# Early requests and a new order of the first spread in an FFN with low-rank adapters, one NeuronCore

## The chip, the core and the metric

The kernel runs on one core of a Trainium2 chip. The metric is the device time of one execution in microseconds (us). TensorE does the matrix products, VectorE and ScalarE the elementwise work, GpSimd (POOL) some of it; SyncE (SP), ScalarE and POOL each issue DMAs on a queue of their own. PEld is TensorE's loading of weights.

## The reference

128 batches of 32 tokens, width 512. Each batch has an adapter (ids 3 to 7 of 8), a pair of matrices A and B of rank 16. The adapter's output goes through a gated FFN of inner width 1376, whose weights are integers with one scale per row, and is added to x.

```python
B_sel, A_sel = B[adapter_ids], A[adapter_ids]
Bx  = einsum('bni,bri->bnr', x, B_sel)
c   = einsum('bnr,bor->bno', Bx, A_sel)
gate = c @ (gate_w * gate_s).T
up   = c @ (up_w * up_s).T
out  = x + (silu(gate) * up) @ (down_w * down_s).T
```

## The kernel before

The product of A with the gate and up weights is formed once: ag = A^T W for all 8 adapters (128 = 8 x 16 rows) and 2752 columns, in six chunks n = 0 to 5 (ag_products(n), L689; gate and up alternate, widths 512, 512, 512, 512, 352, 352), scaled per column on VectorE (ag_stage, L551) and split into a high part (ScalarE, ag_high) and a low part (POOL, ag_low). After that a token needs only u = B x, then u times ag.

The 128 batches are sorted by adapter on the chip (products of one-hot rows, take_order, find_routes), and worked through in 16 groups g of 8 batches (256 tokens). A group has at most two adapters in nearly all cases. For each group: load_x(g) brings its 8 batches (8 DMAs of 64 KB, rows of 512 bytes) into one of six slots of x_ring; x_high on ScalarE and x_low on POOL split it; down_ranks(g) forms u; mask_u, um_high, um_low mask and split it; spread_u (with the constant selector `spread`) arranges it into w; gate_up(g, c), c = 0 to 5, forms gate and up of one sixth of the inner width, take_gate the silu (ScalarE), make_h the product (VectorE), split_high and split_low its two halves; down(g-1, ...) is spread over the steps of group g in SLICES; finish_y adds to x.

Group 0, the first spread, is different: it uses all adapters at once (um and ag_hi, ag_lo, four products for each block), interleaved with the six ag_products. Group 1 already uses ag_cur[1], the rows of its own two adapters. These get there through DRAM: store_ag(n) (L259) writes ag_hi and ag_lo of chunk n to ag_split, and first_ag(n) (L268) reads the two adapters' rows of chunk pair n back into ag_cur[1]; it waits until both chunks of the pair are stored. gate_up(1,0), gate_up(1,2) and gate_up(1,4) wait for first_ag(0), (1) and (2). For later groups copy_ag(g) on POOL's queue does the same in one go.

No scheduler sets the order: each engine's program is written out by hand with semaphores, and each engine runs its list in order. SP's list (L225 to L312) issues loads, stores and first_ag; a wait in it holds everything behind it.

Memory is shared in the start: x_ring's slot 1 first holds half of the first raw weights, slot 2 holds A and B, slots 3 to 5 hold the scales. So load_x(2) waits until A and B are split, and load_x(3) comes after the last use of the scales. POOL's list begins with the loads of the weights w1 to w5 (L318, one row of 8 KB or 5.6 KB for each partition) and of the down weights (L356).

Of the kernel before, what the change touches and what calls it, by code (L numbers as in the profile page):

```python
# [7 lines left out]
F32 = mybir.dt.float32  # L8
# [26 lines left out]
WARMUP = (3, 5, 2)  # L35
# [41 lines left out]
def program(nc, x, x_first, id_rows, lora_a, lora_b, w_gu, s_gu, w_down, s_down, spread_const, ag_split, out):  # L77
    with ExitStack() as ctx:
        def sb(name, shape, dt):
            return ctx.enter_context(nc.sbuf_tensor(name, shape, dt))  # L80
# [9 lines left out]
        ones_row = sb("ones_row", [1, P], BF16)  # L90
# [22 lines left out]
        scales = xr[:, 3 * XW:3 * XW + AGW]  # L113
# [28 lines left out]
        ag_ps = [bank[4], bank[5]]  # L142
        row_ps, wide_ps, sort_ps = bank[7][:, 0:2 * P + PER], bank[6][:, 0:P + 4], bank[7]
# [12 lines left out]
        routes_ready = sem("routes_ready")  # L156
        ag_ready, ag_scaled, ag_hi_ready, ag_lo_ready = sem("ag_ready"), sem("ag_scaled"), sem("ag_hi_ready"), sem("ag_lo_ready")
# [68 lines left out]
        def _(sp):  # L226
            sp.dma_start(rows_raw, id_rows).then_inc(rows_in, 16)
            sp.dma_start(w_raw[0], w_gu[:, 0:2 * CW]).then_inc(raw_in[0], 16)
# [41 lines left out]
            load_scales(0)  # L270
            sp.wait_ge(b_in, 16)
            load_scales(1)
# [105 lines left out]
        def _(act):  # L378
# [4 lines left out]
            act.dma_start(w_raw[1], w_gu[:, 2 * CW:4 * CW]).then_inc(raw_in[1], 16)  # L383
# [40 lines left out]
            copy(gt(0)[:, 2 * CW:4 * CW], w_raw[1]).then_inc(raw_cast[1], 1)  # L424
            x_high(0)
# [13 lines left out]
            x_high(1)  # L439
            take_gate(0, 2)  # L440
            split_high(0, 2)
            ag_high(5)
            take_gate(0, 3)
            split_high(0, 3)
            um_high(1)
            x_high(2)
            take_gate(0, 4)
            split_high(0, 4)
            w_high(1)
# [3 lines left out]
            for g in range(1, NG):  # L453
                for c in range(NS):
# [6 lines left out]
                    if c == 1 and g + 2 < NG:  # L461
                        x_high(g + 2)
# [12 lines left out]
        def _(dve):  # L475
# [7 lines left out]
            nc.vector.memset(ones_row[:, :], 1.0)  # L483
            nc.vector.memset(warm[:, :], 0.0).then_inc(warm_ready, 1)
# [61 lines left out]
            def ag_stage(n):  # L546
                width = w_width(n)
                dve.wait_ge(scales_in[n // 2], 16)
# [47 lines left out]
            split_b()  # L596
            find_masks()
# [4 lines left out]
            take_consts()  # L602
# [10 lines left out]
            split_low(0, 3)  # L613
            mask_u(1)
            um_low(1)
            make_h(0, 4)
            split_low(0, 4)
            w_low(1)
# [26 lines left out]
        def _(pe):  # L645
# [12 lines left out]
            def widen_rows():  # L658
# [11 lines left out]
                last.then_inc(rows_wide, 1)  # L670

# [50 lines left out]
            def gate_up(g, c, route):  # L722
# [24 lines left out]
                if g == 0:  # L747
                    pe.wait_ge(um_split, 1)
                    pe.wait_ge(ag_lo_ready, 2 * (c // 2 + 1))
                    any_adapters()  # L750
                    return
# [110 lines left out]
```

## Time and profile before

| | |
|---|---|
| three timed runs | 305.13, 305.94, 306.41 us (median 305.94) |
| the profiled execution | 305.57 us |
| its span in the profile | 303.9 us |
| TensorE busy | 267.7 us, 88% of the span |
| VectorE, ScalarE, POOL busy | 59%, 46%, 37% |
| moved by DMA | 53.81 MB |

The span is one execution, seen by the hardware profiler. Waits are put down to what ended them. A window row gives the stretch, its length, then the busy time of each engine with the number of instructions, the granted clock of TensorE (1.00 is 2.4 GHz, 0.50 is 1.2 GHz), the mean busy share of the 16 DMA engines and what they moved.

### The profile page before, as it was taken

The numbers are of one execution on the slowest core, as the hardware profiler recorded it, in microseconds if no ns is written. First come the engines' busy times: TensorE is split into PE (matmuls) and PEld (weight loads), VectorE is DVE, ScalarE is ACT, GpSimd is POOL, SyncE is SP. The second block draws the span as 40 slices with busy tenths as digits, with TensorE's granted clock in tenths as the row PEclk, the third lists the DMA queues.
The fourth block names the chain that finished last, engine by engine and source line by source line (L and its number), as shares of the span: only waits on it lengthen the run. The fifth ranks groups of instructions, "written<-read, shape, count | busy, mean of one in ns | idle before, by whom it ended". The sixth has DMA issues, their size and how long they took to land.

```text
span 303.9 us, 6599 instructions
## 1 busy us (share of the span) xinstructions
PE 267.7 (88%) x2062; PEld 256.3 (84%) x2062; DVE 180.4 (59%) x340; ACT 139.1 (46%) x250; POOL 111.8 (37%) x165
## 2 busy tenths in 40 slices
PE   6886087780699999999999999999999999999994
PEld 2575087780699999999999999999999999999993
DVE  4660234430667776767676867676767767686721
ACT  3320145310556555555555565645464646455500
POOL 5252063420626272727272635354453534200000
PEclk9999559795599999999999999999999999999999
DMA  7999844559484949597959595959687774641122
GB/s 261 407 406 390 225 132 149 134 158 196 128 216 115 218 127 221 119 220 162 224 132 235 142 212 134 218 152 207 146 199 167 179 162 118 156 103 38 37 74 65
DMA packets 45824, 53.81 MB, mean 177 GB/s; under 512 B 8305, under 2 KB 39794, under 8 KB 43602
## 3 DMA queue, kind: packets, MB, share of 16 engines
q0 software_dynamic: 4944, 29.17, 38.3%
q1 hardware_dynamic: 39682, 22.32, 28.2%
q10 hardware_dynamic: 1152, 1.70, 1.7%
q8 instruction: 29, 0.48, 0.7%
q14 instruction: 17, 0.14, 0.2%
HBM read 40.00 MB, written 11.21 MB: 168 GB/s over the span
## 4 chain that ended last, share of the span: by engine, by line
PE 75%; DMA 14%; SPq 6%; issue 2%; DVE 1%; ACT 1%; ACTq 0%; POOL 0%; DVEq 0%
PE bank L775 54%; PE bank L731 14%; DMA spread_const<-spread_dram 5%; PE bank L700 4%; DMA ag_split_dram<-ag_lo 4%; DMA x_ring<-lora_b_dram 4%; SPq L245 3%; SPq L268 2%; PE bank L719 1%; DMA x_ring<-x_in_dram 1%; PE bank L689 1%; SPq L259 1%; SPq L237 1%; PE bank L720 1%; DVE h L573 0%
## 5 line engine op out<-in xcount | busy, mean ns | idle before, releaser
L775 PE MATMUL bank<-h_split,down_t 128*128 128x256 f32 (+1 forms) x1408 | 190.8, 285 | 0.0
L775 PEld LDWEIGHTS bank<-h_split,down_t 128*128 128x128 f32 (+1 forms) x1408 | 178.2, 191 | 2.1 <-DVE x_ring L586 0.2
L380 ACT ACTIVATE h_split<-h 128x512 fp32r<-128x512 f32 (+2 forms) x97 | 58.4, 602 | 89.8 <-DVE h L573 87.9
L573 DVE TENSOR_TENSOR h<-silu,bank 128x512 f32<-128x512 f32 x96 | 61.4, 640 | 52.5 <-ACT silu L412 51.9
L578 DVE TENSOR_TENSOR h_split<-h,h_split 128x512 fp32r<-128x512 f32 x96 | 64.5, 671 | 34.6 <-ACT h_split L380 34.5
L325 POOL TENSOR_TENSOR xt_lo<-x_ring,xt_hi 128x256 fp32r<-128x256 f32 x60 | 48.6, 838 | 85.2 <-ACT xt_hi L380 85.2
L731 PE MATMUL bank<-w,ag_pair 128*128 128x256 f32 (+1 forms) x330 | 54.8, 285 | 13.4 <-DVE h L573 11.2
L412 ACT ACTIVATE silu<-bank 128x512 f32<-128x512 f32 x96 | 53.1, 553 | 28.2 <-PE bank L731 25.1
L731 PEld LDWEIGHTS bank<-w,ag_pair 128*128 128x128 f32 (+1 forms) x330 | 45.8, 190 | 13.8 <-issue 13.8
L352 POOL DMA_DIRECT2D ag_pair<-ag_split_dram x56 | 28.3, 505 | 35.7 <-PE bank L731 25.6
L586 DVE SCALAR_TENSOR_TENSOR x_ring<-bank,down_scale,x_ring 128x256 f32<-128x256 f32 x64 | 30.5, 476 | 8.4 <-PE bank L775 8.4
L380 ACT ACTIVATE xt_hi<-x_ring 128x1024 fp32r<-128x1024 f32 x16 | 16.8, 1048 | 16.1 <-DMA x_ring<-x_in_dram 13.4
L340 POOL DMA_DIRECT2D b_cur<-b_all x30 | 23.4, 782 | 0.1
L731 PE MATMUL bank<-um_lo,ag_lo 128*128 128x256 f32 (+1 forms) x22 | 7.0, 320 | 12.8 <-POOL ag_lo L330 11.4
L330 POOL TENSOR_TENSOR ag_lo<-ag,ag_hi 128x512 fp32r<-128x512 f32 (+1 forms) x6 | 7.1, 1184 | 25.4 <-ACT ag_hi L380 25.4
L731 PEld LDWEIGHTS bank<-um_lo,ag_lo 128*128 128x128 f32 (+1 forms) x22 | 4.7, 215 | 13.7 <-DVE h L573 11.7
L700 PE MATMUL bank<-xt_lo,b_cur 128*64 128x256 f32 x60 | 15.4, 288 | 0.0
L700 PE MATMUL bank<-xt_hi,b_cur 128*64 128x256 f32 x60 | 15.4, 288 | 0.0
L689 PE MATMUL bank<-h_split,a_lo 128*128 128x512 f32 (+1 forms) x24 | 10.7, 447 | 1.0 <-DMA h_split<-w_gu_dram 1.0
L689 PE MATMUL bank<-h_split,a_hi 128*128 128x512 f32 (+1 forms) x24 | 10.2, 425 | 0.0
L518 DVE CAST spread<-spread_const 64x128 fp32r<-64x128 bf16 x1 | 0.2, 218 | 14.2 <-DMA spread_const<-spread_dram 14.2
L700 PEld LDWEIGHTS bank<-xt_lo,b_cur 128*64 128x64 f32 x60 | 8.5, 141 | 0.0
(86 smaller groups left out, 145.4 us busy)
## 6 DMA issues: line engine op xcount, KB each, us to landing
ag_pair<-ag_split_dram POOLq DMA_DIRECT2D x56, 344.0 KB, 6.5
x_ring<-x_in_dram SPq DMA_DIRECT2D x120, 64.0 KB, 3.1
out_dram<-x_ring SPq DMA_DIRECT2D x120, 64.0 KB, 4.4
h_split<-w_gu_dram POOLq DMA_DIRECT2D x3, 1024.0 KB, 10.6
down_t<-w_down_dram POOLq DMA_DIRECT2D x4, 704.0 KB, 21.0
b_cur<-b_all POOLq DMA_DIRECT2D x30, 64.0 KB, 2.6
h_split<-w_gu_dram POOLq DMA_DIRECT2D x2, 704.0 KB, 15.8
x_ring<-s_gu_dram SPq DMA_DIRECT2D x2, 512.0 KB, 7.4
```

The lines of the kernel that those rows point to most:

```text
L325: last = nc.gpsimd.tensor_tensor(xt_lo[:, at], x_slot(g)[:, at], xt_hi[:, at], ALU.subtract)
L340: pool.dma_start(b_cur[:, g % 2, :, place * AR:(place + 1) * AR].bitcast(F32), b_all[:, :, :, :].rearrange("p c n q -> p c (n q)")[:, :, b ...
L352: pool.dma_start(ag_cur[g % 2][pair_rows(w_part, place), :].bitcast(F32), ag_split[bass.ds(a, 1)].rearrange("a q r f -> (a q r) f")).then_ ...
L380: return nc.scalar.activation(dst, src, ACT.Copy)
L412: nc.scalar.activation(used(silu, s % 2, c), used_ps(gate_ps[s % 2], c), ACT.Silu).then_inc(silu_ready, 1)
L573: nc.vector.tensor_tensor(used(h, s % 2, c), used(silu, s % 2, c), used_ps(up_ps[s % 2], c), ALU.mult).then_inc(h_ready, 1)
L578: nc.vector.tensor_tensor(split_part(g, 1, c), used(h, s % 2, c), split_part(g, 0, c), ALU.subtract).then_inc(lo_ready, 1)
L586: nc.vector.scalar_tensor_tensor(x_c, by_batch(y_ps[q % 2]), down_scale[:, c:c + 1], x_c, ALU.mult, ALU.add).then_inc(y_ready, 1)
L689: last = nc.tensor.matmul(ag_ps[n % 2][:, 0:width], part[:, c, :], weights[:, c, :], start=(c == 0 and part is a_lo), stop=(c == DC - 1 an ...
L700: last = nc.tensor.matmul(by_batch(u_ps[0:rows, :]), part[:, c, :], by_chunk(xp[:, :], c), start=(n == 0), stop=(n == len(terms) - 1))
L731: last = nc.tensor.matmul(dst[0:size, b * GT:(b + 1) * GT], part[:, col:col + size], rhs, start=(m == 0), stop=(m == len(terms) - 1))
L775: last = nc.tensor.matmul(y_ps[q % 2], down_t[0:size, c, n, :], h_split[0:size, g % 2, part, n, :], start=start, stop=stop)
```

## The change

- The spread selector (kb), B and down_scale are asked for at the start of SP's list, behind the first weights; B was on ScalarE's queue.
- The scales have their own memory. The first two chunks' scales come as one row of 4 KB and are put on all partitions by two products of a row of ones with that row (broadcast_scales), float32, into banks 2 and 3; ScalarE copies them out (scale_copy). They stand in place of the second and third batch of warm-up products. The next two chunks' scales are asked for on ScalarE's queue.
- The weights w1 to w5 lie in DRAM as four rows of 2 KB (1.4 KB for the last two) per partition, and POOL starts to ask for them when the ids are in instead of A.
- SP: x(2) goes ahead of the first stores, x(3) ahead of first_ag(0), the stores of chunks 4 and 5 ahead of first_ag(1).
- POOL: copy_b(1) ahead of ag_low(0). VectorE: the selector's cast ahead of find_masks, and smaller swaps. ScalarE: x_high(1) behind ag_high(5), um_high(1) ahead of split_high(0,3), w_high(1) ahead of split_high(0,4), and in the steady state x_high(g+2) after step 2 in place of step 1.

```diff
@@ sync @@
-            sp.dma_start(w_raw[0], w_gu[:, 0:2 * CW]).then_inc(raw_in[0], 16)
+            sp.dma_start(scales[0:1, 0:2 * CW], s_gu[:, 0:2 * CW]).then_inc(scales_in[0], 16)
+            sp.dma_start(w_raw[0], w_first[:, 0:2 * CW]).then_inc(raw_in[0], 16)
+            sp.dma_start(b_f, lora_b).then_inc(b_in, 16)
+            sp.dma_start(kb[:, :], spread_const).then_inc(consts_in, 16)
+            sp.dma_start(down_scale[:, :], s_down).then_inc(down_scale_in, 16)
...
-            load_scales(0)
-            sp.wait_ge(b_in, 16)
-            load_scales(1)
             sp.wait_ge(order_ready, 1)
             sp.wait_ge(raw_cast[0], 1)
             load_x(1)
             load_scales(2)
-            sp.dma_start(kb[:, :], spread_const).then_inc(consts_in, 16)
-            sp.dma_start(down_scale[:, :], s_down).then_inc(down_scale_in, 16)
             sp.wait_ge(routes_ready, 1)
...
-            store_ag(0)
-            store_ag(1)
             sp.wait_ge(a_split, 1)
             sp.wait_ge(b_split, 1)
             load_x(2)
+            store_ag(0)
+            store_ag(1)
+            load_x(3)
             first_ag(0)
             store_ag(2)
             store_ag(3)
-            first_ag(1)
             store_ag(4)
             store_ag(5)
+            first_ag(1)
             first_ag(2)
-            for g in range(3, X_RING):
+            for g in range(4, X_RING):
                 load_x(g)
@@ gpsimd @@
-            pool.wait_ge(a_in, 16)
+            pool.wait_ge(rows_in, 16)
             for n in range(1, 2 * NC):
-                pool.dma_start(gt(n), w_gu[:, w_offset(n):w_offset(n) + DC * w_width(n)]).then_inc(w_in[n], 16)
+                pool.dma_start(gt(n).rearrange("p (c f) -> p c f", c=DC), w_gu[n - 1].rearrange("c p f -> p c f")).then_inc(w_in[n], 16)
...
-            ag_low(0)
             pool.wait_ge(routes_ready, 1)
             copy_b(1)
+            ag_low(0)
@@ scalar @@
-            act.dma_start(b_f, lora_b).then_inc(b_in, 16)
+            act.dma_start(scales[:, 2 * CW:4 * CW], s_gu[:, 2 * CW:4 * CW].to_broadcast([P, 2 * CW])).then_inc(scales_in[1], 16)
...
+            def scale_copy(n):
+                act.wait_ge(bcast_ready, n + 1)
+                copy(scales[:, scale_columns(n)], scale_ps[n][:, 0:w_width(n)]).then_inc(scale_copied, 1)
...
-                    if c == 1 and g + 2 < NG:
+                    if c == 2 and g + 2 < NG:
                         x_high(g + 2)
@@ tensor @@
+            def broadcast_scales(n):
+                pe.wait_ge(scales_in[0], 16)
+                nc.tensor.matmul(scale_ps[n][:, 0:w_width(n)], ones_f[:, :], scales[0:1, scale_columns(n)],
+                                 start=True, stop=True).then_inc(bcast_ready, 1)
...
-            warm_up(WARMUP[0])
+            warm_up(WARMUP)
             widen_rows()
-            warm_up(WARMUP[1])
+            broadcast_scales(0)
+            broadcast_scales(1)
             sort_products()
-            warm_up(WARMUP[2])
```

SP's list in the first spread, before: the selector's load, the first stores, then x(2) (rows on x_in_dram stand for eight DMAs each), and first_ag(0).

```order
L245 DMA x_ring<-x_in_dram 128x128
L232 DMA x_ring<-s_gu_dram 128x704
L277 DMA spread_const<-spread_dram 64x128
...
L259 DMA ag_split_dram<-ag_hi 8x16x512 [waits ag_lo_ready,ag_hi_ready]
L259 DMA ag_split_dram<-ag_lo 8x16x512
...
L237 TENSOR_LOAD order [waits b_split,a_split]
...
L268 ISA [waits ag_stored0]
L268 DMA ag_pair<-ag_split_dram 32x2x512 x2
```

The same stretch of SP's list now:

```order
L238 DMA scales<-s_gu_dram 128x704
L215 TENSOR_LOAD routes [waits routes_ready]
...
L243 TENSOR_LOAD order [waits b_split,a_split]
...
L251 DMA x_ring<-x_in_dram 128x128
L265 DMA ag_split_dram<-ag_hi 8x16x512 [waits ag_lo_ready,ag_hi_ready]
L265 DMA ag_split_dram<-ag_lo 8x16x512
...
L243 TENSOR_LOAD order
...
L274 ISA [waits ag_stored0]
L274 DMA ag_pair<-ag_split_dram 32x2x512 x2
```

The selector's load has gone from here to the start; x(2) stands ahead of the stores, and x(3) (the second load of `order`) between the stores and first_ag(0).

ScalarE's list around steps 2 and 3 of the first spread, before (silu is take_gate, h_split is split_high, xt_hi is x_high):

```order
L380 ACTIVATE xt_hi<-x_ring 128x1024 [waits u_ready,x_loaded1]
L412 ACTIVATE silu<-bank0 128x512 [waits h_ready,gu_ready]
L380 ACTIVATE h_split<-h 128x512 [waits h_ready]
L380 ACTIVATE ag_hi<-ag 128x352 [waits ag_scaled]
L412 ACTIVATE silu<-bank2 128x512 [waits h_ready,gu_ready]
```

And now:

```order
L418 ACTIVATE silu<-bank0 128x512 [waits h_ready,gu_ready]
L382 ACTIVATE h_split<-h 128x512 [waits h_ready]
L382 ACTIVATE ag_hi<-ag 128x352 [waits ag_scaled]
L382 ACTIVATE xt_hi<-x_ring 128x1024 [waits u_ready,x_loaded1]
L418 ACTIVATE silu<-bank2 128x512 [waits h_ready,gu_ready]
```

x_high(1) has moved from ahead of take_gate(0,2) to behind ag_high(5).

## Rows read from the trace of the kernel before

**Rows 1.** The page, its first line: span and instructions.

```profile
span 303.9 us, 6599 instructions
```

**Rows 2.** Waits, 0 to 115 us: us in total, times, longest.

```profile
DVE spread L518 <- DMA spread_const<-spread_dram: 14.2, 1, 14.2
ACT xt_hi L380 <- DMA x_ring<-x_in_dram: 13.4, 1, 13.4
PE bank L731 <- POOL ag_lo L330: 11.4, 1, 11.4
PE bank L731 <- DVE h L573: 11.2, 1, 11.2
```

**Rows 3.** The chain that ended last, 30 to 90 us: start, us, what.

```profile
46.76 6.72 DMA ag_split_dram<-ag_lo
...
58.66 4.89 DMA ag_split_dram<-ag_lo
```

**Rows 4.** Timeline: start, us, engine, line, operation, count, idle before and releaser.

```profile
41.07 2.80 POOL L325 TENSOR_TENSOR xt_lo<-x_ring,xt_hi 128x256 fp32r<-128x256 f32 x4
...
55.08 1.06 PE L731 MATMUL bank<-w,ag_pair 128*128 128x256 f32 x4 [2.22 <-DVE w L567]
...
78.67 1.21 PE L731 MATMUL bank<-w,ag_pair 128*128 128x256 f32 x4 [11.19 <-DVE h L573]
...
84.71 0.64 PE L731 MATMUL bank<-w,ag_pair 128*128 128x256 f32 x4
...
90.78 1.04 ACT L380 ACTIVATE xt_hi<-x_ring 128x1024 fp32r<-128x1024 f32 x1
...
94.51 0.67 DVE L573 TENSOR_TENSOR h<-silu,bank 128x512 f32<-128x512 f32 x1
...
95.32 0.64 PE L731 MATMUL bank<-w,ag_pair 128*128 128x256 f32 x4
...
97.46 0.40 PE L731 MATMUL bank<-w,ag_pair 128*96 128x256 f32 x2
...
99.38 0.64 PE L731 MATMUL bank<-w,ag_pair 128*128 128x256 f32 x4
```

**Rows 5.** Timeline of SP's issues: start, us, transfer, count.

```profile
15.23 4.05 SPq L245 DMA_DIRECT2D x_ring<-x_in_dram  x8
...
31.04 1.09 SPq L259 DMA_DIRECT2D ag_split_dram<-ag_lo  x1
...
41.08 3.34 SPq L268 DMA_DIRECT2D ag_pair<-ag_split_dram  x4
44.52 0.70 SPq L259 DMA_DIRECT2D ag_split_dram<-ag_hi  x1
...
63.72 3.06 SPq L268 DMA_DIRECT2D ag_pair<-ag_split_dram  x4
```

**Rows 6.** Issues of x(1), x(2), first_ag(2)'s last: KB each, us to landing.

```profile
x_ring<-x_in_dram SPq DMA_DIRECT2D x8, 64.0 KB, 13.7
...
x_ring<-x_in_dram SPq DMA_DIRECT2D x8, 64.0 KB, 2.7
...
ag_pair<-ag_split_dram SPq DMA_DIRECT2D x2, 88.0 KB, 8.3
```

**Rows 7.** Windows: stretch, length, engines, clock, DMA share, GB/s.

```profile
2.00:30.00 28.00, 21.65 (x110) 15.44 (x108) 13.02 (x33) 7.47 (x11) 11.90 (x16) 1.00 1.06 392
...
31.00:32.00 1.00, 0.00 (x0) 0.00 (x0) 0.00 (x0) 0.00 (x0) 0.00 (x0) 0.69 1.18 160
...
34.00:36.00 2.00, 0.00 (x0) 0.00 (x0) 0.37 (x2) 0.00 (x0) 0.00 (x0) 0.50 0.52 202
...
45.00:52.00 7.00, 5.70 (x47) 5.39 (x46) 3.26 (x6) 3.48 (x6) 1.26 (x2) 1.00 0.53 171
```

**Rows 8.** Timeline of the start: warm-up products, cast of the first weights.

```profile
4.09 2.31 PE L656 MATMUL bank<-warm 128*128 128x512 bf16 x5
...
6.97 0.84 DVE L591 CAST h_split<-x_ring 128x1024 fp32r<-128x1024 int32 x1
```

More of the change, by code:

```diff
@@ L34 @@
 AGW = 2 * F
-WARMUP = (3, 5, 2)
+WARMUP = 3
 X_RING = 6
@@ L74, in w_offset, with program @@
     return sum(DC * w_width(m) for m in range(n))
-def program(nc, x, x_first, id_rows, lora_a, lora_b, w_gu, s_gu, w_down, s_down, spread_const, ag_split, out):
+def program(nc, x, x_first, id_rows, lora_a, lora_b, w_first, w_gu, s_gu, w_down, s_down, spread_const, ag_split, out):
     with ExitStack() as ctx:
@@ L112, in program @@
         b_f = xr[:, 2 * XW + DC * P:2 * XW + 2 * DC * P]
-        scales = xr[:, 3 * XW:3 * XW + AGW]
+        scales = sb("scales", [P, AGW], F32)
         ag = sb("ag", [P, 2, CW], F32)
@@ L382, in _ @@
             act.dma_start(a_f, lora_a).then_inc(a_in, 16)
-            act.dma_start(w_raw[1], w_gu[:, 2 * CW:4 * CW]).then_inc(raw_in[1], 16)
+            act.dma_start(w_raw[1], w_first[:, 2 * CW:4 * CW]).then_inc(raw_in[1], 16)
             act.dma_start(x_slot(0), x_first).then_inc(x_loaded[0], 16)
-            act.dma_start(b_f, lora_b).then_inc(b_in, 16)
+            act.dma_start(scales[:, 2 * CW:4 * CW], s_gu[:, 2 * CW:4 * CW].to_broadcast([P, 2 * CW])).then_inc(scales_in[1], 16)
             act.wait_ge(warm_ready, 1)
             nc.scalar.activation(table_scratch[:, :], warm[:, 0:1], ACT.Silu).then_inc(table_in, 1)
+            def scale_copy(n):
+                act.wait_ge(bcast_ready, n + 1)
+                copy(scales[:, scale_columns(n)], scale_ps[n][:, 0:w_width(n)]).then_inc(scale_copied, 1)
             def ag_high(n):
@@ L424, in _ @@
             copy(gt(0)[:, 2 * CW:4 * CW], w_raw[1]).then_inc(raw_cast[1], 1)
+            scale_copy(0)
+            scale_copy(1)
             x_high(0)
@@ L438, in _ @@
             ag_high(4)
-            x_high(1)
             take_gate(0, 2)
@@ L442, in _ @@
             ag_high(5)
+            x_high(1)
             take_gate(0, 3)
+            x_high(2)
+            um_high(1)
             split_high(0, 3)
-            um_high(1)
-            x_high(2)
             take_gate(0, 4)
+            w_high(1)
             split_high(0, 4)
-            w_high(1)
             take_gate(0, 5)
@@ L483, in _ @@
             nc.vector.memset(ones_row[:, :], 1.0)
+            nc.vector.memset(ones_f[:, :], 1.0)
             nc.vector.memset(warm[:, :], 0.0).then_inc(warm_ready, 1)
@@ L547, in ag_stage @@
                 width = w_width(n)
-                dve.wait_ge(scales_in[n // 2], 16)
+                if n < 2:
+                    dve.wait_ge(scale_copied, n + 1)
+                else:
+                    dve.wait_ge(scales_in[n // 2], 16)
                 dve.wait_ge(ag_ready, n + 1)
@@ L596, in _ @@
             split_b()
+            take_consts()
             find_masks()
@@ L612, in _ @@
             make_h(0, 3)
-            split_low(0, 3)
             mask_u(1)
             um_low(1)
+            split_low(0, 3)
             make_h(0, 4)
+            w_low(1)
             split_low(0, 4)
-            w_low(1)
             make_h(0, 5)
@@ L748, in gate_up @@
                     pe.wait_ge(um_split, 1)
+                    pe.wait_ge(scale_copied, 2)
                     pe.wait_ge(ag_lo_ready, 2 * (c // 2 + 1))
@@ L837 @@
         part = (gate_w, up_w)[n % 2][f0:f0 + width]
-        columns.append(part.reshape(width, DC, P).transpose(2, 1, 0).reshape(P, DC * width))
-    w_gu = np.concatenate(columns, axis=1)
+        columns.append(part.reshape(width, DC, P).transpose(1, 2, 0))
+    w_first = columns[0].transpose(1, 0, 2).reshape(P, DC * CW)
     s_gu = np.concatenate([np.asarray((L0_ffn_gate_s, L0_ffn_up_s)[n % 2])[CHUNKS[n // 2][0]:sum(CHUNKS[n // 2]), 0]
@@ L849 @@
               "lora_b_dram": by_adapter(np.asarray(L0_cond_B).transpose(0, 2, 1)),
-              "w_gu_dram": w_gu, "s_gu_dram": s_gu, "w_down_dram": w_down,
+              "w_first_dram": w_first, **{f"w_gu{n}_dram": columns[n] for n in range(1, 2 * NC)}, "s_gu_dram": s_gu, "w_down_dram": w_down,
               "s_down_dram": np.asarray(L0_ffn_down_s).reshape(DC, P).T,
@@ L857 @@
     ag_split = nc.dram_tensor("ag_split_dram", (NA, 2, R, AGW), F32, kind="Internal").ap()
-    program(nc, *aps, ag_split, out)
+    first = list(arrays).index("w_gu1_dram")
+    last = first + 2 * NC - 1
+    program(nc, *aps[:first], aps[first:last], *aps[last:], ag_split, out)
     r = run_bass_kernel_spmd(nc, [arrays], core_ids=[0])
```

5 lines of the change are left out of this document (3 added, 2 removed).

## The prediction

> **What bounds the kernel now.** I read the page first: the profiled execution spans 303.9 us [rows 1], its run took 305.57, and the three timed runs have a median of 305.94, 0.4 above it. So 1.7 us lie outside the span, and nothing in the change touches them. From gate_up(2,0) on, which starts at 84.71, groups follow each other every 14.67 us (84.71 to 99.38) with TensorE busy throughout [rows 4]. What can be won lies before 84.71, so the question is when gate_up(2,0) starts.
>
> Next the waits of the first 115 us. VectorE sits 14.2 us for the spread selector, and behind it TensorE 11.4 us for ag_lo; later TensorE sits 11.2 us for h [rows 2]. A sum of these two would promise over 20 us. The chain of waits says otherwise: between them the end runs through SyncE (SP) and its DMAs, through the stores of ag_split (6.72 and 4.89 us) [rows 3]. In SP's own list the order is: x(2), first_ag(0) at 41.08, the stores of chunk pair 1 from 44.52, then first_ag(1), the stores of pair 2, first_ag(2) at 63.72, and only then x(3) to x(5) [rows 5]. The last piece of first_ag(2) was issued at its end, about 66.2, and landed 8.3 us later, at 74.5, because POOL's copies for group 2 had begun with it [rows 6]. gate_up(1,4) needs that piece. In the trace it began at 78.67 for another reason: ScalarE stood in x_high(3), waiting 13.4 us for x(3), with the silu of (1,3) queued behind it and h behind that [rows 2, 4]. So behind the visible 11.2 us stall stands a second one, ending at 74.5, 4.2 us earlier.
>
> **The change part by part.** *Spread selector early, its cast earlier on VectorE.* The 14.2 us wait goes, and with it the 11.4 us of TensorE [rows 2]. What is late next is first_ag(0), below. Before, the wait for it ended at 41.08 [rows 5]; this end does not come from the selector.
>
> *SP's queue.* Its transfers are served in order. Before, x(1), issued from 15.23, took 13.7 us to land beside POOL's weight loads, where x(2), issued from about 35, took 2.7 [rows 5, 6]. The four stores of chunk pair 0 were issued by 32.1, and first_ag(0), which waits for them, began at 41.08. In the new order x(2), 0.52 MB in the same 512-byte rows as x(1), stands ahead of these stores. Bound of its price: at the 392 GB/s that the queues moved together from 2 to 30 us it is 1.3 us, at the 160 GB/s of the microsecond in which x(1) was all but alone 3.3 [rows 7]. I take 3.3, the row with the same packets. On the other side the 0.52 MB broadcast of the first scales goes: 1.3 us at 392 GB/s. That x(1) is asked for about 6 us earlier (the wait for B's load is gone) brings nothing to this point, since the engines were full from 2 to 30 us [rows 7]. So first_ag(0) begins at 41.1 - 1.3 + 3.3 = 43.1, later than before, with 41.1 as the lower end.
>
> From there I follow SP with its old durations. first_ag(0) takes 3.34 to issue: 46.4. The stores of pair 1 took from 44.52 to 53.48 (46.76 + 6.72), 9.0 us from first issue to landed: 55.4 [rows 3, 5]. The stores of pair 2 no longer wait for first_ag(1); they are queued right behind, 0.72 MB at the 171 GB/s of stretch 45 to 52, in which stores made up most of the traffic, 4.2 us: 59.6 [rows 7]. first_ag(1) is issued from 55.4 on, in between. first_ag(2) begins at 59.6 instead of 63.72. POOL's copy for group 2 waits for the same stores, so they collide again, and the last piece lands 10.8 us after that (63.72 to 74.5): 70.4.
>
> *x(3) ahead of first_ag(0), x_high moved behind c = 2.* x(3) is in long before it is wanted, and the 4.2 us between 74.5 and 78.67 go. So gate_up(1,4) starts at 70.4 instead of 78.67: 8.3 us earlier. From there to gate_up(2,0) the trace needed 6.04 us, at the low clock after the long idle (its first four products took 1.21 us, those at 84.71 took 0.64); a group later the same piece took 4.06 (95.32 to 99.38) [rows 4]. The new idle time in front is shorter, some 4 us, but still there, so I take the middle, 1.0 us gained, with 0 and 2 as ends. **Sum: 8.3 + 1.0 = 9.3 us**, so 305.57 - 9.3 = 296.3 for the profiled execution and 305.94 - 9.3 = 296.6 for the median.
>
> In the steady state the moved x_high (1.04 us) delays silu and h of step 3. h(2,3) ended at 95.18, gate_up(2,5), which needs it, began at 97.46 [rows 4]: 1.05 us later still leaves over 1 us, so I cost it at nothing; without that cover it would be up to 1 us in 13 groups.
>
> *x_high(1) behind ag_high(5).* In the first spread x_low(1), 2.80 us on POOL [rows 4], now starts later and ag_low(5) waits behind it. TensorE can lose x_high and x_low in front of down_ranks(1), some 3.8 us. It is hidden: gate_up(0,5) would end about 52.8 - 11.4 + 3.8 = 45.2 (52.8 is gate_up(1,0)'s start, 55.08, less the idle 2.2 before it), and gate_up(1,0) waits for first_ag(0), whose last piece is issued at 46.4 and needs 2.7 or more. If the SP queue were ahead of this, the 3.8 would show.
>
> *Two one-row products in place of seven warm-ups.* They stand between widen_rows and sort_products; behind them TensorE needs w_raw's casts, which ended at 7.81, before ag_products(0) [rows 8]. The five warm-ups took 2.31 us for 128x512, 0.46 each; by that the two products cost 0.9 and end before the sort is ready. The trace has no product of true float32, so the price is open upwards, to the 3.7 us from 4.09 to 7.81 without effect on the path; beyond it, it still falls into the idle time in front of gate_up(1,0). The Trainium skill (FP8 and Floating Point Precision, TensorE Precision Notes) says that true FP32 takes four passes; by it, as an estimate, the two would cost 3.7 us in place of 0.9 and the total would not move. No run here shows it yet.
>
> *Weights in 2 KB rows, POOL starting on the ids, copy_b(1) ahead of ag_low(0), scale copies on ScalarE.* The bytes stay. Rows of 2 KB went at 202 GB/s with the DMA engines 0.52 busy from 34 to 36 us, when only such stores were in flight [rows 7], thus at full rate for the engines that carried them; so I take 0, with the upper end among the rivals. The rest lies ahead of 27.8 us and moves into the wait for first_ag(0).
>
> **The rivals.** *The queue is open* (chance 0.10): x(2) and the stores slip through between POOL's packets. Then TensorE's two long stalls both go: gate_up(1,0) at 55.08 - 11.4 = 43.7 and group 1 at 14.67 us: 58.4 instead of 84.71, 279.6 us. For it: x(2) landed in 2.7 us once POOL was through. Against: first_ag(2) would have to land 16 us sooner than by the sum.
>
> *Only bytes count* (0.15): the place in SP's queue has no price. Then x(2) moves into spare time, first_ag(0) begins at 39.8, and all behind it 3.3 us sooner: 293.3. Against it stand the 13.7 and 2.7 us of one kind of load [rows 6]. The Trainium skill (DMA: Bandwidth & Descriptors, Issuing engines are not separate DMA queues) says that DMAs interleave on the same 16 engines and that the choice of the issuing engine only saves issue time. By that rule it would be 293.3; the trace agrees only in part, since what stood in front within a queue decided the landing.
>
> *Only x(3) helps* (0.15): the stores and first_ag(2) end no sooner than before, at 74.5, since x(2) and x(3) both stand ahead of them in SP's queue. Then 4.2 us are left, at the low clock: 301.7.
>
> *Slower* (0.05): the 2 KB rows halve the rate of the loads w1 to w5. Their 4.6 MB take 11.8 us at 392 GB/s [rows 7], thus 11.8 us more; first_ag(2) lands at 82.2, 3.5 us behind the old start of gate_up(1,4): 309.4. It decides from 8.3 us on, that is below some 230 GB/s. Against it: the 2 KB stores above.
>
> **How the numbers follow.** My forecast has 0.52, the rivals 0.10, 0.15, 0.15 and 0.05, and 0.03 are left for no change. The predicted time is 296.6. The forecast's own ends: first_ag(0) at 41.1, the clock's 2 us and a last piece without collision (2.7 instead of 8.3) would together give 288; 3 us more in the queue and no gain of the clock some 301. The range 288.0 to 302.5 takes in the forecast and the two rivals beside it, 0.82. A measurement of this kernel can tell about 0.5% from no change. Faster by over that: 0.91; within it: 0.04; slower: 0.05.
>
> **What would show it.** Right: no wait for spread_const; first_ag(0) issued near 43, first_ag(2) near 60; TensorE idle before gate_up(1,0), (1,2) and (1,4), each ended by ag_pair's DMA; gate_up(1,4) near 70; 14.67 us per group from gate_up(2,0) on. Wrong: first_ag(0) well before 41 (the queue is open), or the loads of w landing well later than 23 us (rows too small).

## The result

The changed kernel takes 297.63 us (median of 4 runs, 294.52 to 298.5), the kernel before in the same comparison 306.18: ratio 0.971, 95% interval 0.963 to 0.978. The forecast was 296.6. The profiled execution took 298.11 with a span of 296.4, so here too 1.7 us lie outside the span, and the span is 7.5 us shorter than in [rows 1]. The medians are 8.6 us apart; the profiled run lies above the median here and below it before.

The page's first line, and then TensorE's waits from 0 to 90 us (us in total, times, longest), both of the changed kernel:

```profile
span 296.4 us, 6600 instructions
```

```profile
PE bank L748 <- DMA ag_pair<-ag_split_dram: 14.0, 3, 5.7
PE bank L717 <- POOL xt_lo L327: 3.1, 1, 3.1
```

No wait for the selector and none for h is left of [rows 2]. In their place stand three waits for ag_pair's DMA, and one for xt_lo in front of down_ranks(1). The timeline of TensorE in the changed kernel (start, us, line, count, idle before and releaser) has the first products of gate_up(1,0), (1,2), (1,4), (2,0), (2,1) and (3,0), and the fourteen products of down that follow gate_up(1,4):

```profile
48.47 1.21 PE L748 MATMUL bank<-w,ag_pair 128*128 128x256 f32 x4 [5.65 <-DMA ag_pair<-ag_split_dram]
...
60.65 1.22 PE L748 MATMUL bank<-w,ag_pair 128*128 128x256 f32 x4 [4.96 <-DMA ag_pair<-ag_split_dram]
...
71.55 0.74 PE L748 MATMUL bank<-w,ag_pair 128*128 128x256 f32 x4 [3.35 <-DMA ag_pair<-ag_split_dram]
72.13 3.00 PE L793 MATMUL bank<-h_split,down_t 128*128 128x256 f32 x14
...
77.20 0.64 PE L748 MATMUL bank<-w,ag_pair 128*128 128x256 f32 x4
...
80.41 0.64 PE L748 MATMUL bank<-w,ag_pair 128*128 128x256 f32 x4
...
91.88 0.64 PE L748 MATMUL bank<-w,ag_pair 128*128 128x256 f32 x4
```

Against [rows 4], gate_up(1,4) moved from 78.67 to 71.55 and gate_up(2,0) from 84.71 to 77.20. These 7.51 us are the whole gain of the span: from gate_up(2,0) to the end it is 219.2 us in both, with 14.68 us per group (77.20 to 91.88).

SP's issues in the changed kernel (start, us, transfer, count), which answer to [rows 5], and the longest DMA pieces of its chain (start, us, what), which answer to [rows 3]:

```profile
16.59 4.00 SPq L251 DMA_DIRECT2D x_ring<-x_in_dram  x8
...
30.97 10.26 SPq L251 DMA_DIRECT2D x_ring<-x_in_dram  x8
43.13 2.88 SPq L274 DMA_DIRECT2D ag_pair<-ag_split_dram  x4
...
55.29 6.42 SPq L274 DMA_DIRECT2D ag_pair<-ag_split_dram  x8
```

```profile
24.78 18.19 DMA ag_split_dram<-ag_lo
...
53.79 5.14 DMA ag_split_dram<-ag_lo
59.08 0.56 SPq L274
...
61.15 10.15 DMA ag_pair<-ag_split_dram
```

x(2) stands ahead of the stores of pair 0 now (16.59) and x(3) ahead of first_ag(0) (30.97); the stores of pair 1 begin at 46.11. The row at 55.29 holds first_ag(1) and first_ag(2) together; the chain has the start of first_ag(2), 59.08. The three long steps are: stores of pair 0 to landing, stores of pair 2 to landing, last pieces of first_ag(2) to landing (71.30).

### The profile page after: what moved, and what is told of

Same layout as the page of the kernel before. It is cut to its first block, busy times and chain, and to the rows that moved or that the text cites. A ratio compares the mean times of both kernels' runs of the same rounds, so it can differ in the third digit from the quotient of the medians.

```text
span 296.4 us, 6600 instructions
## 1 busy us (share of the span) xinstructions
PE 270.8 (91%) x2059; PEld 258.9 (87%) x2059; DVE 179.6 (61%) x341; ACT 141.6 (48%) x252; POOL 112.4 (38%) x165
## 3 DMA queue, kind: packets, MB, share of 16 engines
q0 software_dynamic: 6864, 29.17, 40.1%
## 4 chain that ended last, share of the span: by engine, by line
PE 77%; DMA 16%; SPq 5%; issue 1%; DVE 0%; ACT 0%; DVEq 0%
PE bank L793 56%; PE bank L748 13%; DMA ag_split_dram<-ag_lo 8%; PE bank L717 5%; DMA h_split<-w_gu_dram 4%; DMA ag_pair<-ag_split_dram 3%; SPq L265 3%; PE bank L706 2%; SPq L274 2%; PE bank L736 1%; PE bank L737 1%; DMA silu<-id_rows_dram 0%; DVE ag L563 0%; ACT ag_hi L382 0%; DVE x_ring L598 0%
## 5 line engine op out<-in xcount | busy, mean ns | idle before, releaser
L748 PE MATMUL bank<-w,ag_pair 128*128 128x256 f32 (+1 forms) x330 | 55.5, 288 | 14.0 <-DMA ag_pair<-ag_split_dram 14.0
L748 PEld LDWEIGHTS bank<-w,ag_pair 128*128 128x128 f32 (+1 forms) x330 | 46.5, 193 | 14.6 <-issue 14.6
L570 DVE TENSOR_TENSOR um<-bank,adapter_mask 128x256 f32<-128x256 f32 x16 | 6.7, 419 | 4.1 <-PE bank L717 4.1
L706 PEld LDWEIGHTS bank<-h_split,a_lo 128*128 128x128 f32 x24 | 5.6, 232 | 4.1 <-DMA h_split<-w_gu_dram 2.2
L717 PEld LDWEIGHTS bank<-xt_hi,b_cur 128*64 128x64 f32 x60 | 8.3, 138 | 0.0
```

Of the source, the lines that this page charges most:

```text
L706: last = nc.tensor.matmul(ag_ps[n % 2][:, 0:width], part[:, c, :], weights[:, c, :], start=(c == 0 and part is a_lo), stop=(c == DC - 1 an ...
L717: last = nc.tensor.matmul(by_batch(u_ps[0:rows, :]), part[:, c, :], by_chunk(xp[:, :], c), start=(n == 0), stop=(n == len(terms) - 1))
L748: last = nc.tensor.matmul(dst[0:size, b * GT:(b + 1) * GT], part[:, col:col + size], rhs, start=(m == 0), stop=(m == len(terms) - 1))
```

## The experiments

Times are medians. The kernel before was timed again beside each group of runs, with medians between 305.9 and 306.4 us; the ratios are to that. What an edit of the changed kernel is worth is read against its 297.63 us, the median of four runs that lie 4 us apart, so a difference of 1 or 2 us between two versions can't be told from none.

**The selector alone.** The kernel before with this edit (and the cast of the selector behind split_b):

```diff
+            sp.dma_start(kb[:, :], spread_const).then_inc(consts_in, 16)
+            sp.dma_start(down_scale[:, :], s_down).then_inc(down_scale_in, 16)
             def load_scales(n):
...
             load_scales(2)
-            sp.dma_start(kb[:, :], spread_const).then_inc(consts_in, 16)
-            sp.dma_start(down_scale[:, :], s_down).then_inc(down_scale_in, 16)
```

> The kernel before with one part alone: kb and down_scale asked for behind the first half of the weights, and their casts on VectorE behind split_b. The theory of the prediction (SP's queue and x(3) set the end, the selector's stall is covered by them): the waits of 14.2 us on VectorE and 11.4 us on TensorE go, the end stays, 305.9 us within 1.5. Rival (the visible stall is the price): 11 us less, 295.

Measured: 305.71 us, ratio 0.999 (0.997 to 1.002). Waits of TensorE, 0 to 95 us:

```profile
PE bank L731 <- DVE h L573: 12.5, 1, 12.5
PE bank L700 <- POOL xt_lo L325: 8.1, 1, 8.1
PE bank L731 <- DMA ag_pair<-ag_split_dram: 3.8, 1, 3.8
```

The 11.4 us for ag_lo are gone, and other waits have taken all of it. The largest stall of the profile before was worth nothing by itself. Whether the changed kernel could do without the early selector was not run.

**x(3) early and x_high behind c = 2 alone**, on top of the kernel with the selector early (with the scales in their own memory, since x(3) takes their place):

```diff
             load_x(2)
+            load_x(3)
             first_ag(0)
...
-                    if c == 1 and g + 2 < NG:
+                    if c == 2 and g + 2 < NG:
                         x_high(g + 2)
```

> The kernel before with the selector early (as in the run with that part alone), the scales in their own memory, x(3) ahead of first_ag(0) in SP's queue and x_high behind c = 2; SP's stores stay in the order of before. The prediction priced x(3) alone at 4.2 us (the wait for x(3) behind the landing of first_ag(2)): 301.7. If first_ag(2) lands no sooner than its 74.5 and x(3) brings bytes into the queue ahead of the first_ag transfers, less is left: 303 to 305. If the order of the stores is the whole gain: 305.9.

Measured: 306.63 us, ratio 1.002 (0.999 to 1.006). SP's issues of first_ag(0) and first_ag(2) in the kernel with the selector alone, and then in this one:

```profile
41.39 3.36 SPq L270 DMA_DIRECT2D ag_pair<-ag_split_dram  x4
...
63.45 2.77 SPq L270 DMA_DIRECT2D ag_pair<-ag_split_dram  x4
```

```profile
43.76 2.86 SPq L270 DMA_DIRECT2D ag_pair<-ag_split_dram  x4
...
67.81 2.77 SPq L270 DMA_DIRECT2D ag_pair<-ag_split_dram  x4
```

And gate_up(1,4) on TensorE's timeline of this kernel:

```profile
79.08 1.22 PE L732 MATMUL bank<-w,ag_pair 128*128 128x256 f32 x4 [8.08 <-DMA ag_pair<-ag_split_dram]
```

The wait for x(3) is gone as said, but first_ag(2) starts 4.4 us later (67.81 against 63.45), and TensorE now waits for that until 79.08. 2.4 us of the 4.4 arise in front of first_ag(0), the rest while the stores of pair 1, queued behind x(3), land. The rival "only x(3) helps" falls with this run.

**The stores' order undone** in the changed kernel:

```diff
             store_ag(3)
+            first_ag(1)
             store_ag(4)
             store_ag(5)
-            first_ag(1)
             first_ag(2)
```

> The changed kernel with first_ag(1) back ahead of the stores of chunk pair 2 in SP's queue. By the prediction (these stores then wait for the landing of pair 1 and for the issue of first_ag(1), 4.1 us): first_ag(2) starts at 62.5 to 63.2 instead of 59.1, the last piece lands near 75, and the time is 301. If only bytes count: 297.6 within 0.7.

Measured: 303.43 us, ratio 0.990 (0.986 to 0.994): 5.8 us of the gain lost (5.4 without the slowest run, 308.23). first_ag(2) in SP's list of this run:

```profile
64.45 2.77 SPq L274 DMA_DIRECT2D ag_pair<-ag_split_dram  x4
```

The stores of pair 2 now begin at 57.91, behind first_ag(1), and first_ag(2) starts 5.4 us later than in the changed kernel (59.08), where 3.4 to 4.1 were expected. gate_up(2,0) comes 4.5 us later in the profiled run (81.74). The direction and the mechanism are as predicted, the size is above it.

This kernel and the one of the last experiment both have x(3) early and the old order of the stores, yet this one is 3.2 us faster (303.43 against 306.63, ratios 0.990 and 1.002, their intervals apart). So the other parts of the change, x(2) ahead of the first stores among them, have a share in the gain too; here the stores of pair 1 land sooner, and first_ag(1) begins at 55.04 instead of 58.09. These parts were not taken apart.

**x(3) back behind first_ag(2)** in the changed kernel:

```diff
-            load_x(3)
             first_ag(0)
...
-            for g in range(4, X_RING):
+            for g in range(3, X_RING):
```

> The changed kernel with x(3) back behind first_ag(2) in SP's queue. x(3) added to the kernel before gave nothing, since first_ag(0) and the stores behind it became later by what its wait had cost. If its bytes cost as much here: first_ag(0) starts 2 us sooner, near 41, first_ag(2) as much, and x_high(3), now behind c = 2, waits for x(3) until 70 to 72, so that it is TensorE's (1,5) which waits: 297.6 within 1.5. If the prediction's price of x(3) holds (4.2 us): 301.8.

Measured: 301.41 us, ratio 0.984 (0.980 to 0.989): 3.8 us lost, close to the 4.2 of the prediction and against what I expected of this run. ScalarE's wait for x(3) (0 to 90 us) and the landing of x(3) in the chain:

```profile
ACT xt_hi L381 <- DMA x_ring<-x_in_dram: 9.1, 1, 9.1
```

```profile
69.90 4.75 DMA x_ring<-x_in_dram
```

x(3) lands at 74.65; the silu and h of step (1,3) follow it, and behind them TensorE's down and gate_up(1,5). gate_up(2,0) starts at 82.67, 5.5 us later than in the changed kernel. Of these, 1.4 are not x(3)'s wait, since gate_up(1,4) was late already (72.99 against 71.55). first_ag(0) did not come sooner without x(3) in front: it began at 44.68 instead of 43.13. From 42 to 44 us the DMA engines of this run were 0.12 busy at 32 GB/s, with the stores of pair 0 still not landed. x(3) was thus not what they waited for; what it was stays open.

**x(2) back behind the stores of pair 0**:

```diff
+            store_ag(0)
+            store_ag(1)
             sp.wait_ge(a_split, 1)
             sp.wait_ge(b_split, 1)
             load_x(2)
-            store_ag(0)
-            store_ag(1)
             load_x(3)
```

> The changed kernel with x(2), and SP's wait for the splits that stands ahead of it, put back behind the four stores of chunk pair 0. If the place in SP's queue has the price that the prediction gave it (3.3 us): first_ag(0) starts 3 us sooner than 43.1, the last piece of first_ag(2) lands 3 us sooner, and the time is 294.3. If only bytes count, or the stores end with the stream of the other queues anyway: first_ag(0) stays within 1 us of 43.1, 297.6 within 0.7. If x(2) then comes too late for ScalarE's x_high(2), the first spread ends later, and there is a stall in front of gate_up(0,4) or (0,5); it shows in the end only if it outlasts the wait for first_ag.

Measured: 296.37 us, ratio 0.967 (0.960 to 0.974), not to be told from the changed kernel. SP's list:

```profile
23.50 18.18 SPq L251 DMA_DIRECT2D x_ring<-x_in_dram  x16
41.87 2.87 SPq L274 DMA_DIRECT2D ag_pair<-ag_split_dram  x4
```

first_ag(0) comes 1.3 us sooner, not 3.3. The sixteen issues of x(2) and x(3) hold SP for 18 us, where the eight of x(2) took 4.00 in the changed kernel (16.59), and first_ag(0) stands behind them. So the run gives only a lower bound for what x(2)'s place costs the stores: they had landed by the time SP came to first_ag(0). TensorE also waited 6.3 us for b_cur; after that only 0.6 us were left to wait for first_ag(0).

**Weights in 8 KB rows again** (and their layout in DRAM to match):

```diff
-                pool.dma_start(gt(n).rearrange("p (c f) -> p c f", c=DC), w_gu[n - 1].rearrange("c p f -> p c f")).then_inc(w_in[n], 16)
+                pool.dma_start(gt(n), w_gu[n - 1]).then_inc(w_in[n], 16)
```

> The changed kernel with the weights w1 to w5 in one row per partition (8 KB and 5.6 KB) as before, in place of 2 KB and 1.4 KB rows: 1920 packets fewer on POOL's queue. The prediction put the 2 KB rows at nothing: 297.6 within 0.7. If 2 KB rows cost packets' time: POOL's loads land sooner and all behind them up to 4 us sooner, 293.6. If smaller rows let the other queues in sooner: the loads on SP land later, up to 300.

Measured: 297.42 us, ratio 0.971 (0.964 to 0.979), the same time as with 2 KB rows. Inside it is not the same. Transfers asked for from 9 to 15 us (x(1)) and from 2 to 8 us (w1 to w5), with KB each and median us to landing, in the changed kernel and then with 8 KB rows:

```profile
x_ring<-x_in_dram SPq DMA_DIRECT2D x8, 64.0 KB, 7.4
...
h_split<-w_gu_dram POOLq DMA_DIRECT2D x3, 1024.0 KB, 13.7
h_split<-w_gu_dram POOLq DMA_DIRECT2D x2, 704.0 KB, 20.4
```

```profile
x_ring<-x_in_dram SPq DMA_DIRECT2D x8, 64.0 KB, 14.9
...
h_split<-w_gu_dram POOLq DMA_DIRECT2D x3, 1024.0 KB, 12.5
h_split<-w_gu_dram POOLq DMA_DIRECT2D x2, 704.0 KB, 17.3
```

With 2 KB rows x(1) lands in half the time and the weights 1 to 3 us later. With 8 KB rows TensorE waits 10.0 us for xt_lo(1) instead of 3.1. With 2 KB rows that is hidden behind first_ag(0); with 8 KB rows gate_up(1,0) waits 0.5 us for w instead and starts at 49.01, against 48.47, and the wait for first_ag(1) behind it covers that. So the small rows hand service from POOL's queue to SP's. The Trainium skill (DMA: Bandwidth & Descriptors, Queues, rings and completion order) says that each DMA engine goes round the queues one packet at a time; the trace is in keeping with it, since the profile counts 1920 more packets in POOL's queue for the same bytes (6864 against 4944) and the queue beside it goes faster.

**Copy for group 2 only after first_ag(2)** (in the changed kernel):

```diff
                 if g == 2:
+                    pool.wait_ge(first_ag_in[2], 16 * AG_DMAS)
                     for stored in ag_stored:
```

> The changed kernel with POOL's copy of the pair for group 2 behind the landing of first_ag(2), so that the two no longer run side by side. If that collision makes the last piece late (10.2 us from issue to landing, where first_ag(0)'s took 3): it lands by 66, the wait of 3.35 us in front of gate_up(1,4) goes, and the copy for group 2 still lands before gate_up(2,0): 294.3. If the same bytes only change places: gate_up(2,0) waits for the copy instead, 297.6 or up to 3 us more.

Measured: 297.47 us, ratio 0.972 (0.967 to 0.977). The pieces of first_ag(2) (KB each, median us to landing) in the changed kernel and in this one:

```profile
ag_pair<-ag_split_dram SPq DMA_DIRECT2D x4, 88.0 KB, 6.0
```

```profile
ag_pair<-ag_split_dram SPq DMA_DIRECT2D x4, 88.0 KB, 2.4
```

gate_up(1,4), (2,0) and (2,1) of this run on TensorE's timeline, and the stretch from 75 to 80 us (length, busy times of PE, PEld, DVE, ACT, POOL, granted clock, DMA share, GB/s):

```profile
66.93 0.64 PE L749 MATMUL bank<-w,ag_pair 128*128 128x256 f32 x4
...
74.69 1.21 PE L749 MATMUL bank<-w,ag_pair 128*128 128x256 f32 x4 [3.54 <-issue]
...
80.50 0.64 PE L749 MATMUL bank<-w,ag_pair 128*128 128x256 f32 x4
```

```profile
75.00:80.00 5.00, 5.00 (x25) 5.00 (x25) 1.77 (x3) 1.23 (x2) 0.00 (x0) 0.50 0.98 207
```

The last piece of POOL's copy for group 2, issued at 65.80 (KB, us to landing):

```profile
ag_pair<-ag_split_dram POOLq DMA_DIRECT2D x1, 344.0 KB, 8.7
```

The collision is real: gate_up(1,4) starts 4.6 us sooner and waits for nothing. Then TensorE stands 3.5 us in front of gate_up(2,0), for which the profile names no releaser. gate_up(2,0) waits for POOL's copy in the program, and the last piece of that lands at 74.5 (65.80 and 8.7), 0.2 before the start. After that idle time the granted clock is 0.50 (1.2 GHz) and the way from (2,0) to (2,1) takes 5.81 us instead of 3.21. (2,1) starts at 80.50, in the changed kernel at 80.41: idle time and clock gave back all of it.

**Stores in 128 rows.** The changed kernel with ag_split in another order of rows, and the spread selector to match (first_ag and POOL's copies read in the new order too; these lines are left out here):

```diff
-    same = (src // AR == dst // AR % PAIR) & (src % AR // 2 == dst % R)
+    same = (src // AR == dst // AR % PAIR) & (src % AR // 2 == dst % AR // 2)
...
-                    sp.dma_start(ag_split[:, part, :, ag_columns(n)], ag_part[:, ag_columns(n)].bitcast(F32)).then_inc(ag_stored[n // 2], 16)
+                    sp.dma_start(ag_split[:, :, part, ag_columns(n)], ag_part[:, ag_columns(n)].bitcast(F32)).then_inc(ag_stored[n // 2], 16)
...
-    ag_split = nc.dram_tensor("ag_split_dram", (NA, 2, R, AGW), F32, kind="Internal").ap()
+    ag_split = nc.dram_tensor("ag_split_dram", (NA, R, 2, AGW), F32, kind="Internal").ap()
```

> The changed kernel with ag_split laid out as adapter, rank, part, so that each store of ag_hi or ag_lo is 128 rows at one stride instead of 8 times 16, and with the spread selector in that order of rows; bytes and row size stay. If the stores run at half rate because the outer 8 of their shape are spread over only half of the DMA engines: the DMA engines' share goes from about 0.5 to near 1 while only stores run, the 1.8 MB of the pairs 1 and 2 take about 5 us less, first_ag(2) starts near 54 instead of 59.1, gate_up(1,4) near 66.5: 292.6. If the rate of such stores is set elsewhere (2 KB rows, writes): same share, 297.6 within 0.7.

Measured: 288.78 us, ratio 0.945 (0.940 to 0.950), 8.9 us less than the changed kernel. A stretch in which mostly stores run, in the changed kernel and then in this one (columns as above):

```profile
52.00:54.00 2.00, 2.00 (x20) 2.00 (x18) 0.42 (x1) 0.06 (x1) 0.00 (x0) 1.00 0.53 191
```

```profile
46.00:48.00 2.00, 2.00 (x20) 2.00 (x18) 1.24 (x2) 0.63 (x1) 0.00 (x0) 1.00 1.01 340
```

In the second stretch transfers on POOL's queue run beside the stores. The part of SP's queue (packets, MB, share of 16 engines):

```profile
q1 hardware_dynamic: 391, 0.60, 86.5%
```

And SP's issues and gate_up(1,4) and (2,0) of this run:

```profile
39.20 2.77 SPq L274 DMA_DIRECT2D ag_pair<-ag_split_dram  x4
...
48.35 6.10 SPq L274 DMA_DIRECT2D ag_pair<-ag_split_dram  x8
```

```profile
62.83 0.74 PE L748 MATMUL bank<-w,ag_pair 128*128 128x256 f32 x4 [1.21 <-DMA ag_pair<-ag_split_dram]
...
67.01 0.64 PE L748 MATMUL bank<-w,ag_pair 128*128 128x256 f32 x4
```

With the same bytes and rows SP's queue goes from 0.53 of the engines and 191 GB/s (no other queue moved data) to 0.87 and some 300 (0.60 MB in 2 us). gate_up(2,0) starts at 67.01 instead of 77.20. That is more than was expected (292.6 us), for two reasons: first_ag(0) too comes sooner, by 3.9 us, and the idle time in front of gate_up(1,4) is down to 1.2 us, after which the granted clock was 1.00 up to gate_up(2,0) (0.70 in the changed kernel). The Trainium skill (DMA: Bandwidth & Descriptors, Why a DMA increments its semaphore by 16 and not by 1) says that the number of engines is the largest up to 16 that divides the slowest dimension of both sides; that dimension was 8 in the stores and is 128 here. The trace agrees: 8 of 16 engines would be a share of 0.50, and 0.53 was measured.

**What then binds.** Four more versions on top of the stores in 128 rows. The down weights behind the second copy of B:

> The changed kernel with the stores in 128 rows (288.8 us in the run with that part alone) and POOL's four loads of the down weights (2.9 MB) behind its second copy of B instead of ahead of the first. If b_cur, which stood behind them in POOL's queue, is what TensorE waits 4.5 us for, and the same 2.9 MB keep the stores of pair 0 from landing (17.1 us from their issue): the wait for b_cur goes, first_ag(0) starts near 34 instead of 39.2, all behind it sooner, 284 to 286. If the down weights then come late for down(0): a wait there, 289 or more.

Measured: 288.18 us, ratio 0.944 (0.935 to 0.952). The wait for b_cur went, but the stores of pair 0 still took 16.0 us to land, first_ag(0) stayed at 38.99, and the gain cannot be told from none. Then, without that, x(4) and x(5) held back until the copy for group 2 has landed:

> The changed kernel with the stores in 128 rows (288.8 us alone) and x(4) and x(5) asked for only when the pair copy for group 2 has landed, so that their 1.0 MB in 512-byte rows no longer run beside first_ag(2) and that copy. If bytes side by side make the last piece late (8.7 us from issue to landing): it lands 2 to 3 us sooner and the wait in front of gate_up(1,4) goes: 286.5. If only the copy for group 2 collides with it: 288.8 within 1. If x(4) then comes too late for x_high(4): a wait in group 2, 290.

Measured: 289.32 us, ratio 0.947 (0.942 to 0.952): nothing gained; the last piece of first_ag(2) took 8.92 us to land, as with the loads beside it (8.69). Then both ideas together with a new order on SP:

```diff
+            store_ag(0)
+            store_ag(1)
             sp.wait_ge(a_split, 1)
             sp.wait_ge(b_split, 1)
             load_x(2)
-            store_ag(0)
-            store_ag(1)
-            load_x(3)
             first_ag(0)
             store_ag(2)
             store_ag(3)
+            load_x(3)
             store_ag(4)
...
+            sp.wait_ge(ag_in[0], 16 * AG_DMAS)
             for g in range(4, X_RING):
...
+            pool.wait_ge(ag_stored[0], 64)
+            for c in range(DC):
+                pool.dma_start(down_t[:, c, :, :].rearrange("p n d -> p (n d)"),
```

> The stores in 128 rows, x(4) and x(5) behind the copy for group 2, the stores of pair 0 ahead of x(2), first_ag(0) and the stores of pair 1 ahead of x(3), and POOL's loads of the down weights only when the stores of pair 0 have landed. If the DMA engines' bytes in the first 39 us are what keeps the stores of pair 0 (16 to 17 us from issue to landing): they land near 31, first_ag(0) starts there, and TensorE has its own work until 42; then 281 to 284. If the down weights come too late for down(0), the gain goes into that wait: 288.

Measured: 288.42 us, ratio 0.943 (0.939 to 0.947). Chain and TensorE's timeline of this run:

```profile
19.80 9.14 DMA ag_split_dram<-ag_lo
29.13 0.67 SPq L274
```

```profile
42.55 0.73 PE L750 MATMUL bank<-w,ag_pair 128*128 128x256 f32 x4 [0.54 <-DVE w L581]
...
61.88 1.21 PE L750 MATMUL bank<-w,ag_pair 128*128 128x256 f32 x4 [5.03 <-DMA ag_pair<-ag_split_dram]
...
68.19 0.64 PE L750 MATMUL bank<-w,ag_pair 128*128 128x256 f32 x4
```

first_ag(0) now starts 10 us sooner (29.13) and the wait in front of gate_up(1,0) is over, yet gate_up(1,4) gains only 1 us, since the last piece of first_ag(2) still lands with the copy for group 2 beside it. After 5.03 us of idle time the granted clock was 0.61 on the way to gate_up(2,0), which comes at 68.19, 1.2 us later than with the stores in 128 rows alone. The last run lets POOL's copy for group 2 start only after first_ag(2), and has x(3) behind the stores of pair 2:

> The last version (288.4 us) with two things more: POOL's copy of the pair for group 2 only when first_ag(2) has landed, and x(3) behind the stores of pair 2 instead of ahead of them. There the last piece of first_ag(2) took 9.1 us from issue to landing with no x load beside it, only that copy, and TensorE waited 5.0 us for it. If the copy is what makes it late: it lands 3 to 5 us after its issue, gate_up(1,4) starts near 56 instead of 61.9, the copy of 1.4 MB then has some 5 us before gate_up(2,0) is due: 284 to 286. If that copy then ends as late as both did together: TensorE waits in front of gate_up(2,0) instead, 288 within 1.

Measured: 294.07 us, ratio 0.957 (0.953 to 0.962), 5.6 us worse. The pieces of first_ag(2) landed in 2.8 us and gate_up(2,0) started sooner than in all other runs. gate_up(2,0), the issues of x(4) and x(5), and a wait that is new over the whole span:

```profile
65.14 0.64 PE L751 MATMUL bank<-w,ag_pair 128*128 128x256 f32 x4
```

```profile
65.60 11.65 SPq L251 DMA_DIRECT2D x_ring<-x_in_dram  x16
```

```profile
PE bank L796 <- DVE x_ring L601: 7.0, 5, 2.0
```

From gate_up(2,0) to the end it is 229.1 us here, against 219.2 in the changed kernel. x(4) and x(5) came later still (65.60, in the version before it 62.63), and from then on the chain of waits runs through x loads and y stores of the ring. So holding x back seems to have been free as long as the spread was late, and to bind when it was not. That is read from the chain; no run lets x(4) and x(5) go early again in this version. Of the versions run, the four with the stores in 128 rows between 288.2 and 289.3 us are the best and can't be told apart; the plain one (288.78) has the fewest edits.

## Point by point

**What bounds the kernel: right.** That the visible stall of 14.2 and 11.4 us has no price is shown by the selector alone (305.71). That a second one stands behind the 11.2 is shown by x(3) early: there the wait for x(3) is gone, and TensorE waits for first_ag(2) instead, until 79.08. That POOL's copy makes the last piece of first_ag(2) late is shown as well (6.0 us with it, 2.4 without).

**first_ag(0) at 43.1: right number, wrong working.** It began at 43.13, and that it hit so closely is luck. The 3.3 us that I charged for x(2) ahead of the stores measured 1.3 when undone, and there SP's own issuing, for which I had no term, was what first_ag(0) waited for. In the changed kernel it is the landing of the stores (24.78 and 18.19 us, 42.97). Their half of the engines is part of that: with 128 rows first_ag(0) begins at 39.20. What stands in front of them and beside them is the larger part: with x(2) behind them and the down weights held back until they had landed, they landed 9.14 us after their issue. Which of the two does it is open. The down weights behind the second copy of B, with x(2) still in front, left it at 16.0 us.

**The stores behind each other: right.** first_ag(1) from 55.29 (said 55.4), first_ag(2) at 59.08 (59.6), the last piece at 71.3 (70.4). Undone, the order costs 5.8 us. That these stores ran on half the engines, and so could be faster still, I did not see.

**x(3) and x_high: half right.** In the changed kernel x(3)'s place is worth 3.8 us (said 4.2). As a part by itself it is worth nothing, because in that order of SP its loads push first_ag(2) back by 4.4. So its price depends on what stands beside it, and the prediction's 4.2, added as a term of its own, holds only in the changed kernel. Nor do the 5.8 and the 3.8 split the gain of 8.6 between them: with either edit undone the kernel still gains, 2.7 us without the new order of the stores and 4.5 without x(3) early. The move of x_high behind step 2 cost nothing from gate_up(2,0) on, as said (219.2 us before and now).

**The sum: 9.3 said, 7.5 measured in the span** (8.6 between the medians). gate_up(1,4) moved by 7.1 instead of 8.3: the last piece came 0.9 late, and TensorE began 0.3 after it. The clock's term of 1.0 was mis-sized: the piece from (1,4) to (2,0) took 5.65 us instead of 6.04, a gain of 0.4. The first four products ran faster than before (0.74 us instead of 1.21), but the next fourteen took 3.00, and the granted clock over the piece was 0.70, against 0.68 before. With the idle time down to 1.2 us (stores in 128 rows) it was 1.00, and the piece took 4.18.

**The one-row products: the price was off, the cover held.** The two products on TensorE's timeline of the changed kernel (each leaves two records):

```profile
3.64 3.77 PE L686 MATMUL bank<-scales,ones_f 1*128 1x512 f32 x4
```

They take 3.77 us, some four times my 0.9 and all of the 3.7 that I had as free. Behind them ag_products(0) still waits 0.9 us for the cast of the weights, so the path did not move. The Trainium skill's four passes (FP8 and Floating Point Precision, TensorE Precision Notes), by which I had estimated 3.7, agree with the trace. The 3.8 us for x_high(1) and x_low(1) in front of down_ranks(1) showed as a wait of 3.1, hidden behind first_ag(0), as said.

**2 KB rows: right that they cost nothing at the end**; the rival by which they halve the rate is out (weights 1.2 and 3.1 us later). What I missed is that they change who is served. Two smaller readings of the prediction were off and move no term: in the stretch from 34 to 36 us, read as stores alone, two loads of x(2) had already been issued, and x(1) was asked for 5.0 us sooner (10.21 instead of 15.23), not about 6.

**The other rivals.** "Only bytes count" would have needed first_ag(0) at 39.8. "The queue is open" did not happen. With the order of SP and the down weights changed it can be brought about (first_ag(0) at 29.13), but on top of the stores in 128 rows it gave nothing (288.42 against 288.78 us), since first_ag(2) and the copy for group 2 hold gate_up(1,4) back. So the 26 us of this rival asked for more than an open queue.

**Not tested apart:** the selector, the one-row products with the scales' own memory, POOL's earlier start and the smaller swaps on POOL, VectorE and ScalarE were not undone in the changed kernel. What each of them adds is open.

## What to carry over

A sum of visible stalls is no forecast: for each one, follow the queue to what is late next, and expect that an edit's worth depends on what else is late: x(3) early was worth nothing in the kernel before and 3.8 us in the changed one. When the DMA engines show a share near one half while only one kind of transfer runs, look at the outer dimension of its shape before moving transfers about: here that edit, made on top of the change, was worth as much as the whole change. An idle time can cost more than itself: behind 3.5 us in front of gate_up(2,0) TensorE went on at a granted clock of 0.50, which cost 2.6 us more.

## What the runs showed of the hardware

- Stores of 8 times 16 rows (2 and 1.4 KB each) ran with a share of 0.53 of the DMA engines at 191 GB/s, the same bytes as 128 rows with 0.87 at some 300. The share of 0.52 had stood in [rows 7], and I read it as full rate of the engines that took part, without asking why only half did.
- Issues can hold the issuing engine: sixteen of 64 KB took SP 18.18 us (eight took 4.00 elsewhere). That SP's queue was full is my reading; no row shows how full it was.
- Smaller rows in POOL's queue sped up SP's: x(1) landed in 7.4 us beside 2 KB rows and in 14.9 beside 8 KB rows.
- After 3.5 us of idle TensorE the way from (2,0) to (2,1) took 5.81 us at a granted clock of 0.50, otherwise 3.21.
- Two float32 products of one row, 1x128 by 1x512, took 3.77 us in four records, 1.9 each; a bfloat16 one of 128x128 by 128x512 took 0.46 [rows 8].
- A small transfer was late beside a large one: the four pieces of first_ag(2), 88 KB each, landed in 6.0 us beside POOL's copy (four times 344 KB) and in 2.4 without it.
